# Roots moved to ScalarE, the order of ScalarE's and VectorE's queues changed, and a second store queue, in a recurrent layer followed by a hyperbolic transformer block

**Profiler page.** The page is one execution under the profiler, slowest core; times in us unless marked ns, Lnnn a source line. Parts: engine busy times, 40 slices in busy tenths (PEclk is TensorE's granted clock), DMA queues, the critical chain, the costliest instruction groups (busy, mean ns, idle before and its releaser), DMA issues.

```text
span 453.5 us, 11214 instructions
## 1 busy us (share of the span) xinstructions
PE 315.8 (70%) x4225; PEld 220.3 (49%) x4225; DVE 308.8 (68%) x1006; ACT 263.9 (58%) x648; POOL 127.9 (28%) x124
## 2 busy tenths in 40 slices
PE   5799899785445476737999997853268579899300
PEld 4454455453233244535777766753145356577300
DVE  0037589889996997762656653798657866566874
ACT  1223233233347648777999983986557367646834
POOL 2000727365345746660000000000101246462400
PEclk9788666659568758865999999975588689899855
DMA  4538410000111011110222341200000000000033
GB/s 117 152 84 186 99 46 1 3 2 0 27 26 27 1 27 27 26 49 24 72 66 77 104 127 52 83 1 0 0 1 2 0 0 1 1 2 0 0 94 93
DMA packets 34978, 19.28 MB, mean 43 GB/s; under 512 B 3473, under 2 KB 34098, under 8 KB 34930
## 3 DMA queue, kind: packets, MB, share of 16 engines
q1 hardware_dynamic: 34592, 18.49, 15.9%
q10 hardware_dynamic: 338, 0.15, 0.1%
HBM read 11.98 MB, written 6.65 MB: 41 GB/s over the span
## 4 chain that ended last, share of the span: by engine, by line
DVE 29%; PE 27%; ACT 14%; issue 11%; DMA 8%; SPq 5%; POOL 4%; DVEq 0%; ACTq 0%; POOLq 0%
PE ps L1861 6%; DMA Vb<-v_scratch 5%; PE ps L1921 3%; PE ps L1800 3%; PE ps L1672 3%; DMA x_st<-in_x_dram 2%; PE ps L1871 2%; ACT QK L965 2%; ACT X L950 2%; DVE Tq L1232 2%; PE ps L1848 2%; DVE X L1429 1%; PE ps L1792 1%; ACT SQT L822 1%; SPq L522 1%
## 5 line engine op out<-in xcount | busy, mean ns | idle before, releaser
L779 ACT ACTIVATE hsT<-ps 128x32 f32<-128x32 f32 x128 | 25.2, 197 | 68.2 <-PE ps L1672 68.2
L893 ACT ACTIVATE Pb<-ps 128x1024 f32<-128x1024 f32 x64 | 61.9, 1022 | 4.4 <-PE ps L1848 3.9
L749 POOL TENSOR_TENSOR UP<-QK,RU 128x512 f32<-128x512 f32 x8 | 8.3, 1040 | 143.0 <-DVE RU L1459 141.9
L1672 PE MATMUL ps<-hsT,wh_sb 128*32 128x32 f32 x1016 | 40.2, 232 | 5.5 <-ACT hsT L779 2.5
L1800 PE MATMUL ps<-wqkv_sb,uT 128*128 128x384 f32 x64 | 34.6, 706 | 10.6 <-ACT uT L808 7.0
L1672 PEld LDWEIGHTS ps<-hsT,wh_sb 128*32 128x32 f32 x1016 | 24.4, 127 | 35.8 <-ACT hsT L779 34.0
L1861 PE MATMUL ps<-Pb,Vb 128*32 128x128 f32 x1024 | 35.9, 283 | 3.0 <-DMA Vb<-v_scratch 2.1
L1297 DVE COPY x_st<-ps 128x512 f32<-128x512 f32 x32 | 22.1, 692 | 23.1 <-PE ps L1861 23.1
L1921 PE MATMUL ps<-uT,w_sb 128*128 128x512 f32 x64 | 37.0, 713 | 0.0
L813 ACT ACTIVATE QK<-ps 128x1024 f16<-128x1024 f16 x28 | 27.6, 1016 | 15.5 <-PE ps L1792 15.5
L1932 PEld LDWEIGHTS ps<-w_sb,Pb 128*128 128x128 f32 x256 | 31.4, 192 | 8.2 <-issue 6.7
(11 more groups left out here) (260 smaller groups left out, 829.0 us busy)
## 6 DMA issues: line engine op xcount, KB each, us to landing
v_scratch<-Vaug SPq DMA_DIRECT2D x16, 144.0 KB, 2.5
Vb<-v_scratch SPq DMA_DIRECT2D x32, 72.0 KB, 2.0
x_st<-in_x_dram SPq DMA_DIRECT2D x32, 64.0 KB, 2.3
X<-in_x_dram SPq DMA_DIRECT2D x16, 128.0 KB, 3.8
o_scratch<-ob SPq DMA_DIRECT2D x32, 64.0 KB, 2.0
out_dram<-X SPq DMA_DIRECT2D x16, 128.0 KB, 2.5
ada<-ada_scratch SPq DMA_DIRECT2D x4, 384.0 KB, 5.7
U<-o_scratch SPq DMA_DIRECT2D x8, 128.0 KB, 2.9
```

The source lines that it names most:

```text
L779: A.activation(hsT[par][:, s * N:(s + 1) * N], ps[:, par, s * N:(s + 1) * N], ACT.Tanh).then_inc(h_ready, 1)
L893: A.activation(Pb[par][:, 2 * hf:2 * hf + 2, :, :].rearrange("p g j q -> p (g j q)"), ps[:, bank:bank + 2, :].rearrange("p g c -> p (g c)" ...
L1672: ins = mm(ps[c:c + 32, par, s * N:(s + 1) * N], wh_sb[:, c:c + 32], rhs, start=False, stop=s == STEPS - 1, skip_group_check=True)
```

**Starting point.**

- time, median of 3 runs: 451.97 us (451.91 to 452.27)
- profiled execution: its own time, its span: 455.25 us, 453.5 us
- PE busy: 315.8 us (70%)
- DVE busy: 308.8 us (68%)
- ACT busy: 263.9 us (58%)
- POOL busy: 127.9 us (28%)
- chain that ended last, by engine: DVE 29%, PE 27%, ACT 14%, issue 11%, DMA 8%
- stores of the output, 16 of 128 KB: 2.5 us each from issue to landing

**Computes.**

```python
norm     = lambda x: sqrt(sum(x * x)).clip(1e-7)
logmap0  = lambda x: arctanh(clip(norm(x), 1e-7, 1 - 1e-5)) * x / norm(x)
expmap0  = lambda v: tanh(norm(v)) * v / norm(v)
plin     = lambda x, w, b: expmap0(logmap0(x) @ w + b)
def mobius_add(x, y):
    x2, y2, xy = sum(x * x), sum(y * y), sum(x * y)
    return ((1 + 2*xy + y2) * x + (1 - x2) * y) / (1 + 2*xy + x2*y2).clip(1e-7)

h[t+1] = tanh(h[t] @ Wh + x[t] @ Wx + b)               # 128 steps, h[0] = cond
x = x + h
shift1, scale1, gate1, shift2, scale2, gate2 = split(cond @ w_ada + b_ada, 6)
xm = expmap0(layer_norm(logmap0(x)) * (1 + scale1) + shift1)
q, k, v = [to_heads(plin(xm, w, b)) for w, b in qkv]   # 16 heads of 8
o  = expmap0(softmax(logmap0(q) @ logmap0(k).T / sqrt(8)) @ logmap0(v))
x1 = mobius_add(x, expmap0(gate1 * logmap0(plin(from_heads(o), w_o, b_o))))
xm = expmap0(layer_norm(logmap0(x1)) * (1 + scale2) + shift2)
ff = plin(plin(xm, w_f1, b_f1), w_f2, b_f2)            # 128 -> 512 -> 128
out = x + mobius_add(x1, expmap0(gate2 * logmap0(ff)))
```

**Modification.**

- Projections: the clip factors of the pairs 1, 2 and 3 and the two roots in the norm of the last pair are no longer made by Newton steps on DVE (eight or nine short operations each) but by a Sqrt on ACT and a reciprocal on DVE. The last pair's norm ends in the second projection instead of the third, and the centring, modulation and squares of the last two groups stand one projection earlier.
- Attention's end: the output transposes and products of the units 0 and 1 stand among the last attention steps on PE (units 0 and 1 use PSUM banks 1 and 2 for the product); the normalisation of the last batch item stands behind the first gate on DVE.
- Second norm and feed-forward: on ACT the sums of unit 5 stand ahead of the root of the variance, and the copy of a unit's transposed rows ahead of the centring (and of the residuals 6 and 7) instead of behind; on DVE the new x of unit 3 stands behind unit 0's quadratic form.
- End: unit 6's and unit 7's DVE work and the Tanh of the third chain are reordered; the sums of unit 7 stand ahead of the outputs of the units 2 and 3, whose work is put into the waits of the last chain; of the last two units' two stores each, one is issued by ACT.

```diff
@@ -396,2 +399,6 @@
+        def product_bank(v):
+            return 1 + v if v < 2 else 6 + v % 2
         def z_place(k):
...
@@ -713,6 +724,5 @@
             project(1, 1, 1)
-            project(2, 0, 2)
             for u in range(2):
                 modulate(GROUPS - 2 + u, u, u0_last, u + 1)
-            for j in range(3, GROUPS - 2):
+            for j in range(2, GROUPS - 2):
                 project(j, j % 2, j // 2 + 1)
@@ -814,2 +824,7 @@
+            def root_late(squared, rooted, count, to, at):
+                act.wait_ge(squared, count)
+                A.activation(S[:, to, 0:PAIRW], S[:, at, 0:PAIRW], ACT.Sqrt).then_inc(rooted, 1)
             def squares_qkv(j, par):
@@ -822,2 +837,4 @@
                     A.activation(SQT[:, :, k, :], Tq[par][:, :, k, :], ACT.Square).then_inc(sqt_done, 1)
+                    if k == 2 and j in (0, 2, 4):
+                        root_late(late_us_sq, late_us_root, j // 2 + 1, 17, 16)
@@ -851,2 +868,6 @@
                 roots(j)
+                if j == 0:
+                    root_late(late_xn_sq, late_xn_root, 1, 1, 0)
+                if j == 1:
+                    root_late(late_var_sq, late_var_root, 1, 6, 14)
                 if j > 1:
@@ -869,6 +890,6 @@
                 project(j, j % 2)
-                if j == 2:
+                if j == 1:
                     for u in range(2):
                         centred_u(GROUPS - 2 + u, u)
-                if j == 3:
+                if j == 2:
                     for u in range(2):
...
-            def output(v):
+            def scaled_x2(v):
@@ -1008,7 +1029,15 @@
                 scaled(v, lambda v, t: X2[:, v * GW + t * D:v * GW + (t + 1) * D], ax2_ready)
+            def scaled_gate(v):
+                for t in range(TILES):
+                    at = slice(v * GW + t * D, v * GW + (t + 1) * D)
+                    ins = A.activation(GA[:, at], GA[:, at], ACT.Copy, scale=BE[:, TILES * v + t:TILES * v + t + 1])
+                ins.then_inc(gb_ready, 1)
+            def output(v):
+                scaled_x2(v)
                 if v % 2:
-                    for t in range(TILES):
-                        at = slice(v * GW + t * D, v * GW + (t + 1) * D)
-                        ins = A.activation(GA[:, at], GA[:, at], ACT.Copy, scale=BE[:, TILES * v + t:TILES * v + t + 1])
-                    ins.then_inc(gb_ready, 1)
+                    scaled_gate(v)
@@ -1027,4 +1056,4 @@
             residual(1)
-            root_var(1)
             sums(5)
+            root_var(1)
             for v in range(2):
@@ -1035,2 +1064,3 @@
             root_clip(0)
+            copy_uT3(0)
             residual(3)
@@ -1038,3 +1068,2 @@
                 centred(v)
-            copy_uT3(0)
             for c in range(CHUNKS):
@@ -1065,10 +1094,15 @@
                     root_xn(2)
-                if v in (0, 2):
-                    for w in (v + 4, v + 5):
-                        residual(w)
+                if v == 6:
+                    tanh(3)
+                if v == 0:
+                    residual(4)
+                    residual(5)
                 later = (v + 3, v + 4) if v % 2 and v + 4 < UNITS else ()
-                for w in later:
-                    centred(w)
                 if v + 2 < UNITS:
                     copy_uT3(v + 2)
+                if v == 2:
+                    residual(6)
+                    residual(7)
+                for w in later:
+                    centred(w)
                 if v == 0:
@@ -1079,4 +1113,2 @@
                     square_u3(w)
-                if v == 5:
-                    tanh(3)
@@ -1084,9 +1116,15 @@
                 hidden(v)
-            for v in range(4):
-                output(v)
+            output(0)
+            output(1)
             squares(UNITS - 1)
+            output(2)
+            scaled_x2(3)
             root_norms(4)
             tanh(4)
+            scaled_gate(3)
             for v in range(4, UNITS):
                 output(v)
+            for v in range(UNITS - 2, UNITS):
+                act.wait_ge(y_done, v + 1)
+                store_y(act, v, 1)
@@ -1205,4 +1243,4 @@
                 pair(i)
-            late_clip = clip_pair(GROUPS // 2 - 3)
-            some(late_clip, 2)
+            for u in range(2):
+                sum_u(2 + u, u, squ_done, uss_done)
             states(GROUPS - 1, 1, GROUPS // 2)
@@ -1257,24 +1295,66 @@
-            def weave(first, second, each):
+            def clip_late(i):
+                dve.wait_ge(uss_done, 2 * i + 2)
+                at = slice(PAIRW * i, PAIRW * (i + 1))
+                V.tensor_scalar(S[:, 16, 0:PAIRW], USS[:, at], EPS2, None, ALU.max).then_inc(late_us_sq, 1)
+                yield
+                dve.wait_ge(late_us_root, i)
+                run(clip1.link(V.tensor_scalar(S[:, 18, 0:PAIRW], S[:, 17, 0:PAIRW], 1.0 / CLIP, 1.0, ALU.mult, ALU.max)))
+                V.reciprocal(RU[:, at], S[:, 18, 0:PAIRW]).then_inc(ru_ready, 1)
-                for _ in second:
-                    some(first, each)
+            def norm_late(i):
-            def both(first, then):
+                link, add = ln1.link, ln1.add
+                at = slice(PAIRW * i, PAIRW * (i + 1))
+                mean, var = MV[:, at, 0], MV[:, at, 1]
-                yield from first
-                yield from then
+                def row(k):
+                    return S[:, k, 0:PAIRW]
-            late = both(late_clip, norm_pair(GROUPS // 2 - 1))
-            weave(late, project(0, 0), 2)
-            weave(late, project(1, 1), 3)
-            chain = both(clip_pair(GROUPS // 2 - 2), late)
-            weave(chain, project(2, 0), 3)
-            run(chain)
-            run(project(3, 1))
-            chain = clip_pair(GROUPS // 2 - 1)
-            weave(chain, project(4, 0), 2)
-            run(chain)
-            for j in range(5, GROUPS):
-                run(project(j, j % 2))
+                yield from link(V.tensor_tensor(row(6), mean, mean, ALU.mult))
+                yield from link(V.tensor_tensor(row(7), row(6), var, ALU.add))
+                add(V.tensor_scalar(XN[0][:, at], row(7), float(D), None, ALU.mult))
+                V.tensor_scalar(row(0), row(7), float(D), EPS2, ALU.mult, ALU.max).then_inc(late_xn_sq, 1)
+                yield from log_norm(V, row, SI[:, 0, 0:PAIRW], SI[:, 1, 0:PAIRW], ln1, lambda: dve.wait_ge(late_xn_root, 1))
+                yield from link(V.tensor_tensor(row(6), row(12), row(12), ALU.mult))
+                yield from link(V.tensor_tensor(row(7), row(6), var, ALU.mult))
+                V.tensor_scalar(row(14), row(7), LN_EPS, None, ALU.add).then_inc(late_var_sq, 1)
+                yield True
+                dve.wait_ge(late_var_root, 1)
+                yield from link(V.reciprocal(row(15), row(6)))
+                yield from link(V.tensor_tensor(LA[:, at], row(12), row(15), ALU.mult))
+                V.scalar_tensor_tensor(LB[:, at], LA[:, at], -1.0, mean, ALU.mult, ALU.mult).then_inc(ln_ready, 1)
+            def with_clip(j, par, pair):
+                steps, clip = project(j, par), clip_late(pair)
+                some(steps, 1)
+                if j:
+                    for u in range(2):
+                        sum_u(2 * pair + u, u, squ_done, uss_done)
+                some(steps, 1)
+                some(clip, 1)
+                some(steps, 2)
+                run(clip)
+                return steps
+            norm = norm_late(GROUPS // 2 - 1)
+            steps = with_clip(0, 0, 1)
+            until(norm)
+            some(steps, 3)
+            for _ in range(3):
+                some(norm, 2)
+                some(steps, 1)
+            run(steps)
+            steps = project(1, 1)
+            for _ in range(5):
+                some(steps, 1)
+                some(norm, 3)
+            until(norm)
+            some(steps, 3)
+            run(norm)
+            run(steps)
+            for j in range(2, GROUPS):
+                run(with_clip(j, j % 2, j // 2 + 1) if j in (2, 4) else project(j, j % 2))
...
@@ -1317,3 +1397,2 @@
             normal(N - 2, 0)
-            normal(N - 1, 1)
@@ -1537,2 +1616,3 @@
             gate(0)
+            normal(N - 1, 1)
             for v in range(1, 5):
@@ -1567,3 +1647,2 @@
             new_x(2)
-            new_x(3)
             dve.wait_ge(up_ones, 2)
@@ -1571,2 +1650,3 @@
             clip_v(0)
+            new_x(3)
             modulate3(2)
@@ -1606,3 +1686,9 @@
             until(chain)
-            hidden(6, chain, 5)
+            quadratic(7)
+            clip_v(7)
+            factor_v(7)
+            some(chain, 5)
+            second(6)
+            some(chain, 5)
+            sum2(5)
             run(chain)
@@ -1612,10 +1698,13 @@
             add_x1(0)
-            gated_sum(2)
+            sum2(UNITS - 1)
+            dve.wait_ge(r32_done, UNITS)
+            chain = second_chain(1)
+            until(chain)
             add_x1(1)
-            gated_sum(3)
+            until(chain)
```

(74 more changed lines are left out.)

**Forecast.** After the recurrence no engine bounds the kernel; a chain through in-order queues ends last. Gains of 4 + 1.5 + 1.5 + 3 + 2 = 12 us give 440 us, range 434 to 447.

**Effect.** Faster: a run takes 2.8% less time than it did.

The changed kernel took 441.56 us (median of 4 runs, 438.95 to 441.82). Its ratio to the kernel before, as recorded, is 0.9716 (95% interval 0.9663 to 0.9768), so it is 2.8% faster, some 12.8 of 452 us. The two medians alone (451.94 and 441.56 us) differ by 10.4 us, a ratio of 0.977, so the gain is known to about 2 us. The kernel before took 451.9, 454.9 and 453.3 us in three sets of runs, so what follows compares kernels by their ratios to it, or stretch by stretch in the traces.

What follows compares the result with a forecast made beforehand.

Steps and rivals of the forecast that it cites:

- Projections, counted 4 us: Projections on DVE: five roots lose about 35 operations, 6 us at 0.17 us each; some filled waits for ACT, so 4 us.
- the collision of GpSimd's modulation with VectorE only moves: Projections: moving the last groups' modulation only moves its collision with DVE; no gain counted for it.
- Attention's end, counted 1.5 us: First gate no longer waits for the last item's normalisation, some 2.5 us; 1.5 us counted.
- The doubt that later stores and loads take half of it back: Attention's end: second half's outputs are stored and loaded later and sums run at ACT's pace, so 1.5 of 2.5 us.
- Unit 5's sums out of the way of the centring, counted 1.5 us: Second norm: unit 5's sums, with 1.28 us of squares, stood ahead of the first centring and now fill a wait.
- The copy ahead of the centrings, counted 3 us: Second norm: unit 0's quadratic form can start some 4 us earlier, the other half's coefficients move along; 3 us counted.
- a TensorE that can swallow some by being busy: From 360 us PE is busy 17 to 19 us of 20 and can swallow some of the copy's gain.
- The end, counted 2 us: Unit 7's sums start near 431 instead of 433.97 us; less work put into the last chain, 2 us.
- The strongest way to a slower kernel: In-order ACT reaches the new roots late, DVE stands still in five waits, late order starves POOL: 455 us; slower 0.04.

**Why the prediction was right, and where its sizes were off.**

The forecast was 440 us, 452 less a sum of five gains of 12 us; the kernel took 441.56 us, 10.4 us less by the medians and 12.8 us less by its ratio of 0.9716 to the kernel before. The idea held that the time lies in a chain through in-order queues and not in one engine's total of work. That the sum fits so closely is partly luck: three terms were too small, two were too large, and the errors cancel.

- **Projections, counted 4 us: the main cause, and larger.** VectorE had 64.6 of 72.0 us of work between the end of the recurrence and the fifth projection's scaling of q; with the roots on ScalarE it had 55.5 us, and that stretch shrank to 65.7 us. With the projections alone put back the kernel took 448.92 us, ratio 0.9855 instead of 0.9716, which is 6.3 us (3 to 9 us by the intervals). About half of the whole gain is shown to be this part's. The term that was mis-sized is the work: the forecast took 35 operations of 0.17 us, 6 us, and 43 instructions with 9.1 us left VectorE. That some of it only filled waits was right: 4 of 6 us were forecast to be gained, and 6.3 of the 9.1 us came off the stretch. The forecast that the collision of GpSimd's modulation with VectorE only moves was right too: with the place of the last two groups' modulation alone put back the ratio was 0.9728, and the projection that it slows was the fourth with 17.1 us instead of the third with 16.6 us.
- **Attention's end, counted 1.5 us: about 3 us.** The way from the last exponential to the first gate fell from 8.21 to 5.26 us, and with this part alone put back it was 8.38 us. The doubt that later stores and loads take half of it back was wrong: the 13.8 us to the first half's coefficients are the same in all traces, and the stretch behind them differs by 0.2 us. By time the part alone was not separated (443.44 us, ratio 0.9744, 1.3 us with overlapping intervals).
- **Unit 5's sums out of the way of the centring, counted 1.5 us: 0.4 us.** The step looked at ScalarE's queue alone. VectorE had begun 1.14 us of new x before the root came back and finished the coefficients only at 301.97 us, so the centring waited 1.41 us for VectorE where it had waited for ScalarE. This part was not put back alone; the number is read from the traces.
- **The copy ahead of the centrings, counted 3 us: nothing measurable.** The mechanism at its place was right: unit 0's quadratic form came 3.9 us nearer to the first centring, and the second half's coefficients 2.7 us nearer to the first half's. With the order put back the kernel took 441.71 us, ratio 0.9715, no difference. Part of the gain went because unit 6's rows, made through GpSimd and VectorE, come only 2.1 us sooner, so TensorE waits 3.31 us ahead of them. In some executions the granted clock falls behind that wait from 2.4 to 1.2 GHz (0.50 of full speed in the sixteen matmuls behind it): the stretch from the first half's coefficients to unit 7's second factor was 125.9 us in one execution and 128.8 us in another of the same kernel, and 128.0 us with the copies put back. So by these single traces the new order is worth 2.0 us where the clock holds and costs 0.8 us where it falls. The forecast saw a TensorE that can swallow some by being busy; it swallowed by being idle. The share of executions in which the clock falls stays open: with TensorE kept busy in the wait the median was 440.46 us beside 441.03 us, which does not tell them apart.
- **The end, counted 2 us: 2.9 us,** and 0.6 to 0.7 us in the last stretch, which holds the final stores and which the forecast left out. The sums of the last unit now follow GpSimd's product after 1.07 instead of 4.54 us. From the last unit's second factor to the last addition it was 23.6 us before and 20.7 us in all seven traces with the new end. This part was not put back alone, so its share of the time is read from the traces only.

The strongest way to a slower kernel was ScalarE reaching the roots late. It came about in part: VectorE stands still ahead of the three roots of the clip factors, for 1.65, 2.44 and 0.23 us in the new kernel's first trace and 1.9 to 4.3 us in sum in the six traces with the roots on ScalarE. It does not wait for the norm's two roots, and the 9.1 us of work saved outweigh the waits.

**What to carry to other kernels.**

When a chain of waits passes through in-order queues, take short operations off the engine that is busy nearly all of a stretch, even if another engine then has to answer in time; 9 us of work taken off were worth 6 us here, the rest going into waits for the other engine's answers. When you move an operation ahead of a wait, look at both engines that end the wait: taking one out of the way shows the other. And where a reordering lets TensorE run ahead of the rows that it needs later, look at the granted clock behind its next wait before you count the gain; compare stretches between common events over more than one trace.

**What the runs showed of the hardware.**

- The same kernel with the same wait of 3.31 us of TensorE, and about 8.5 us of nearly steady work ahead of it, had its clock fall in one execution and hold in another. Sixteen matmuls behind it took 3.62 or 1.95 us, and the step between two units 13.9 or 11.8 us, at a granted clock of 0.81 or 1.00 over it. Behind the same wait two units earlier the clock fell in all six traces of kernels with the new order of copies (3.06 to 3.56 us for the sixteen matmuls). In the kernel with the copies put back it fell behind one wait of 2.26 us (the next eight matmuls took 2.09 us) and held behind another (1.16 us). The Trainium skill, TensorE: Matmul & The Clock Gate, Part 1, names 1.2 and 2.4 GHz as the idle and the busy rate; the granted clocks of 0.50 and 1.00 here agree. It says that the number of matmuls at the lower rate at a kernel's start differs from run to run of one kernel; these traces show a like difference for the fall.
- Three copies of VectorE that take 0.42, 0.28 and 0.28 us alone took 1.47, 1.35 and 1.35 us beside GpSimd operations of 1.27 to 1.32 us, one behind the other. The Trainium skill, SBUF — State Buffer, section SBUF: two separate sides, says that a VectorE operation in a 2-port mode and a GpSimd operation take a shared pair of ports as an exclusive lock, whichever starts first, for the whole instruction. The lengths agree with that; no run here shows the mode of the copies.
